# First expert layer: each token only to its two experts, in 15 tiles of slots, and a new order of the instructions

## The chip, the cores and the metric

The kernel runs on one core of one Trainium2 chip. The metric is the time of one execution in microseconds (us), taken on the device. Engines are named as in the profile: PE is TensorE (PEld its weight loads), DVE is VectorE, ACT is ScalarE, POOL is GpSimd, SP is SyncE, whose queue issues most of the transfers.

## The reference, cut to what matters

A decoder of two layers works on 4 sequences of 512 tokens with 128 features, in f32. Its last part has a causal attention and an expert layer, twice. In the first expert layer every token is routed by itself, in the second every sequence as a whole:

```python
def _combine_weights(logits):
    vals, idx = jax.lax.top_k(logits, K)            # K = 2 of E = 8
    w = jax.nn.softmax(vals, axis=-1)
    onehot = (idx[..., None] == jnp.arange(E)).astype(w.dtype)
    return jnp.sum(w[..., None] * onehot, axis=-2)

def _token_moe(h, gw, gb, w1, b1, w2, b2):          # first layer
    cw = _combine_weights(h @ gw + gb)
    out = jnp.zeros_like(h)
    for e in range(E):
        out = out + (gelu(h @ w1[e] + b1[e]) @ w2[e] + b2[e]) * cw[..., e:e + 1]
    return out
```

The hidden width is 512. Only two of a token's eight weights `cw` are not zero.

## The kernel before

**Lanes and stages.** The four sequences run in two lanes: lane 0 takes sequences 0 and 2, lane 1 takes 1 and 3. Each lane has its own buffers and four of the eight PSUM banks, and goes through the stages A (first attention), then twice X0 (cross attention), F0 (a feed-forward by sequence), BU (an attention by sorted bumps), X1 (cross attention), S0 (causal attention), M0 (experts by token), S1 (causal attention), M1 (experts by sequence).

**Order.** Every stage is written five times, once for each engine, as a Python generator whose `yield`s cut it into steps. `weave` merges the two lanes' steps of one engine by a string of bits (`ORDER`): a 0 takes the next step of lane 0, a 1 that of lane 1. So an engine's instructions, with their semaphore waits, stand in one fixed order, and a wait holds up whatever stands behind it on that engine, the other lane's work too. SP's transfers are ordered in the same way. There are 2436 bits for PE.

**M0 before** (`moe_tensor`, `moe_scalar`, `moe_vector`, `moe_pool`; L1617 to L1794). VectorE normalises the tokens (L461), PE turns them (L475), ScalarE applies gain and offset into `ft` (128 features x 512 tokens, L1704), PE makes the logits, and VectorE picks the two best experts of each token (L1741 to L1754) and makes the weights `cw` (zero for the six others). Then all eight experts are applied to all 512 tokens. For an expert there are four *up* products (L1656: 128 columns of the hidden width by 512 tokens), four Gelus of 128x512 (L1714) and 16 *down* products (L1666: for each of four token tiles, four products of 128x128 into one bank). VectorE adds the result to the residual `x`, scaled by the expert's column of `cw` (L1773). All weights of the layer lie in SBUF (`w1`, `w2`). An f32 product is two records in the trace, each with its weight load.

**S0 and S1** (`self_tensor` and its kin). The features are projected, split into three bf16 parts (L486 to L493), parked in DRAM (L513) and read back in a stacked layout (L523). Score banks then go through a ring of three PSUM banks: 44 for the row maxima (L1446, L1448, reduced by VectorE at L1601) and 40 for the exponentials (L1459, L1530), whose diagonals GpSimd cuts (L1559) before the value products (L1471). The keys lie in the low half of `arena`; six rows of it hold ones. Before S0, GpSimd fills that half with zeros and SP writes these rows (L1407); S1 uses them again. The last instruction of S0 on VectorE is the residual sum L1613.

## Time and profile before

| | us |
|---|---|
| median of 3 runs | 1291.0 (1280.56 to 1297.52) |
| the profiled execution | 1293.88 |
| its span | 1292.0, mean granted TensorE clock 0.928 |
| PE busy | 1107.4 (86%) |
| DVE busy | 773.1 (60%) |
| ACT busy | 618.1 (48%) |
| POOL busy | 368.6 (29%) |

Busy times of PE are sums over overlapping records, whose ends are modelled; the distance between the starts of two records tells more. The chain of waits goes back from the last instruction, at each step to what released it. A window gives the busy time of each engine in a stretch of the span. The granted clock is a share of 2.4 GHz: 1.0 is that level, 0.5 is 1.2 GHz.

### The profile page before, as it was taken

Reading aid. Unit: us, or ns where it says so; the run is one execution under the profiler, and the core shown is the slowest. Engines: PE = TensorE matmul, PEld = TensorE weight load, DVE = VectorE, ACT = ScalarE, POOL = GpSimd, SP = SyncE. Lnnn points to the kernel's source line nnn. Section 1 sums busy time; section 2 is a strip of 40 time slices with the busy share of each in tenths; the row PEclk is TensorE's granted clock in tenths of the full one; section 3 lists DMA queues with packets and bytes.
Section 4 is the critical chain, followed back from the end, with each engine's and each line's share of the span. In section 5 each row is a group of like instructions: output and inputs, shape, how many; then the busy total and the mean of one; then the engine's idle time right before and its main releaser. Section 6 shows DMA issues by size and latency. Waiting matters only on the chain.

```text
span 1292.0 us, 20002 instructions
## 1 busy us (share of the span) xinstructions
PE 1107.4 (86%) x7368; PEld 635.7 (49%) x7368; DVE 773.1 (60%) x1984; ACT 618.1 (48%) x1060; POOL 368.6 (29%) x752
## 2 busy tenths in 40 slices
PE   6857768888799999989988877788879999998996
PEld 5754332244344567744465431334334467764455
DVE  2764589974785231487545579985487431278544
ACT  2114438644257643336733346654337753325751
POOL 3031140243344100234412232225344310014421
PEclk9777959998999999999989789999789999999998
DMA  8013000121430000321112200022330000033011
GB/s 265 1 40 79 22 0 1 33 59 37 119 88 4 1 2 1 98 81 22 35 43 68 68 11 1 2 58 64 99 100 7 4 2 1 1 99 99 3 34 49
DMA packets 48791, 58.22 MB, mean 45 GB/s; under 512 B 16589, under 2 KB 41789, under 8 KB 48190
## 3 DMA queue, kind: packets, MB, share of 16 engines
q1 hardware_dynamic: 47830, 56.46, 16.4%
q8 instruction: 59, 0.97, 0.3%
q10 hardware_dynamic: 864, 0.48, 0.1%
q14 instruction: 38, 0.31, 0.1%
HBM read 35.26 MB, written 20.87 MB: 43 GB/s over the span
## 4 chain that ended last, share of the span: by engine, by line
PE 60%; DVE 23%; ACT 5%; issue 5%; POOL 3%; DMA 3%; SPq 1%; ACTq 0%; POOLq 0%; DVEq 0%
PE banks L1666 11%; PE banks L1656 10%; PE banks L1471 5%; PE banks L1459 5%; DVE sb_rmax L1601 4%; PE banks L1446 4%; DVE sb_arena L1391 3%; PE banks L616 2%; DVE sb_arena L1386 2%; PE banks L480 2%; PE banks L956 2%; DVE sb_st L452 2%; ACT sb_arena L1530 2%; PE banks L946 2%; PE banks L687 1%
## 5 line engine op out<-in xcount | busy, mean ns | idle before, releaser
L1601 DVE TENSOR_REDUCE sb_rmax<-banks 128x1 f32<-128x512 f32 (+3 forms) x352 | 206.8, 634 | 82.7 <-PE banks L1448 81.1
L1530 ACT ACTIVATE sb_arena<-banks 128x512 f32<-128x512 f32 x320 | 177.4, 595 | 108.3 <-PE banks L1459 107.3
L1666 PEld LDWEIGHTS banks<-sb_w,sb_arena 128*128 128x128 f32 x1024 | 131.0, 192 | 46.7 <-issue 44.9
L1714 ACT ACTIVATE sb_arena<-banks,sb_b 128x512 f32<-128x512 f32 x128 | 87.5, 687 | 135.3 <-PE banks L1656 134.9
L1559 POOL TENSOR_SCALAR_AFFINE_SELECT sb_arena<-sb_arena 128x256 f32<-128x256 f32 x256 | 99.5, 408 | 169.5 <-ACT sb_arena L1530 168.9
L1446 PE MATMUL banks<-sb_arena,sb_qs 128*128 128x128 bf16 (+3 forms) x512 | 125.3, 311 | 18.1 <-DVE sb_rmax L1601 9.2
L1322 ACT ACTIVATE sb_arena<-banks,sb_negmax 128x512 f32<-128x512 f32 x192 | 115.8, 715 | 41.1 <-PE banks L1267 33.1
L1666 PE MATMUL banks<-sb_w,sb_arena 128*128 128x128 f32 x1024 | 133.5, 275 | 0.0
L1773 DVE SCALAR_TENSOR_TENSOR sb_xall<-banks,sb_region,sb_xall 128x128 f32<-128x128 f32 x160 | 44.9, 342 | 143.9 <-PE banks L1666 143.8
L1656 PE MATMUL banks<-sb_ft,sb_w 128*128 128x512 f32 x256 | 130.2, 599 | 0.1
L1459 PE MATMUL banks<-sb_qs,sb_arena 128*128 128x512 bf16 (+3 forms) x512 | 113.1, 303 | 16.8 <-ACT sb_mrows L577 5.7
L470 POOL TENSOR_SCALAR sb_var<-sb_mv 128x4 f32<-128x4 f32 x40 | 14.1, 353 | 393.5 <-DVE sb_mv L455 393.4
L1035 ACT ACTIVATE sb_arena<-banks 77x512 f32<-77x512 f32 x128 | 71.9, 587 | 49.7 <-PE banks L947 48.7
L1448 PE MATMUL banks<-sb_trib,sb_identb 128*128 128x128 bf16 (+2 forms) x352 | 88.5, 251 | 0.0
L1391 DVE TENSOR_SCALAR sb_arena<-sb_arena,sb_bw 128x2048 f32<-128x2048 f32 x64 | 87.2, 1369 | 1.4
L1471 PE MATMUL banks<-sb_arena,sb_values 128*9 128x256 f32 (+7 forms) x1024 | 87.3, 438 | 0.8 <-POOL sb_arena L1559 0.8
L1446 PEld LDWEIGHTS banks<-sb_arena,sb_qs 128*128 128x128 bf16 x512 | 45.9, 100 | 82.5 <-DVE sb_rmax L1601 34.7
L577 ACT ACTIVATE sb_mrows<-banks 12x512 bf16<-12x512 f32 x64 | 36.7, 575 | 103.3 <-PE banks L568 103.3
L1120 DVE TENSOR_REDUCE sb_rmax<-banks 128x4 f32<-128x308 f32 x128 | 57.2, 472 | 42.6 <-PE banks L937 41.9
L1267 PE MATMUL banks<-sb_arena 128*32 128x512 f32 x512 | 74.6, 657 | 3.3 <-DVE sb_arena L1391 3.0
L1459 PEld LDWEIGHTS banks<-sb_qs,sb_arena 128*128 128x128 bf16 x512 | 39.7, 98 | 59.0 <-ACT sb_arena L1530 17.6
L559 POOL CAST sb_mparts<-sb_negmax 128x16 bf16<-128x16 f32 x64 | 12.6, 197 | 163.4 <-DVE sb_negmax L1129 62.2
(290 smaller groups left out, 1938.2 us busy)
## 6 DMA issues: line engine op xcount, KB each, us to landing
sb_qs<-q_scratch SPq DMA_DIRECT2D x32, 288.0 KB, 4.8
q_scratch<-sb_region SPq DMA_DIRECT2D x16, 384.0 KB, 2.7
sb_arena<-k_scratch SPq DMA_DIRECT2D x16, 288.0 KB, 7.0
sb_arena<-in_chosen SPq DMA_DIRECT2D x8, 514.0 KB, 4.1
sb_w<-in_w SPq DMA_DIRECT2D x2, 2048.0 KB
q_scratch<-sb_region SPq DMA_DIRECT2D x16, 256.0 KB, 2.7
sb_qs<-q_scratch SPq DMA_DIRECT2D x32, 96.0 KB, 2.5
k_scratch<-sb_region SPq DMA_DIRECT2D x8, 384.0 KB, 2.7
```

The source lines that it names most:

```text
L1322: i = nc.scalar.activation(L.dist[h % 3][:, kb, :], (b2_, b3)[h % 2], ACT.Abs, bias=L.zk[:, kb, h:h + 1])
L1391: nc.vector.tensor_scalar(L.dist[h % 3], L.dist[h % 3], bw[:, 1, h:h + 1], bw[:, 1, h:h + 1], ALU.min, ALU.subtract).then_inc(L.sem("hat"), 1)
L1446: nc.tensor.matmul(o[:, i * kl:(i + 1) * kl], L.qs[:, h // 2, t * 128:kl], L.ks[:, key_of(h), 0:kl], start=(i == 0), stop=False)
L1448: nc.tensor.matmul(o[:, 0:nh * kl].rearrange("p (h k) -> p h k", k=kl)[:, :, t * 128:kl], identb[:], trib[:].unsqueeze(1).to_broadcast([12 ...
L1459: i = nc.tensor.matmul(o[:, at:at + S - kb * 128], L.ks[:, key_of(h), kb * 128:(kb + 1) * 128], L.qs[:, h // 2, kb * 128:S], start=(n == 0 ...
L1471: last = nc.tensor.matmul(sums_of(acc, j + g * GROUP)[:, kb * 128:S], values_of(L.values[:, kb, :], g * GROUP + j), L.probs[:, (NK * g + n ...
L1530: nc.scalar.activation(L.probs[:, u % SLOTS, :], bank_of(SELF_ORDER, ring, ("key", u)), ACT.Exp)\
L1559: i = nc.gpsimd.affine_select(out=o, in_=o, pattern=[[0, 2], [1, 128]], compare_op=ALU.is_ge, fill=0.0, base=0, channel_multiplier=-1)
L1601: nc.vector.tensor_reduce(L.rmax[:, t, g * GROUP + h0:g * GROUP + h0 + nh], bank_of(SELF_ORDER, ring, ("max", step))[:, 0:nh * kl] .rearra ...
L1656: nc.tensor.matmul(ups[k % 2], (L.chosen if l else w1)[:, e, at:at + 128], L.ft[:], start=True, stop=True).then_inc(L.sem("up"), 1)
L1666: i = nc.tensor.matmul(downs[o % 2][:, t * 128:(t + 1) * 128], L.hb[:, e % 2, c, t * 128:(t + 1) * 128], second, start=(c == 0), stop=(c = ...
L1714: nc.scalar.activation(L.hb[:, e % 2, c, :], ups[k % 2], ACT.Gelu, bias=L.chosen[:, e, 2 * DFF + c:2 * DFF + c + 1] if l else b1[:, e, c:c ...
```

## The change

M0 gets five programs of its own, `route_sync`, `route_tensor`, `route_scalar`, `route_pool` and `route_vector`; `moe_*` are left to M1. What they do for a sequence:

1. The picks as before. The 512 x 2 choices are then given slots. Each expert has a *home* tile of 128 slots (tiles 0 to 7); what is over 128 goes to *over* tiles (8 to 14), which are handed out to the experts in order. 15 tiles always hold 1024 choices, and all 15 are computed, whatever the routing. The rank of a choice among those of its expert comes from five small bf16 products with a triangle and a matrix of ones (`constants`, loaded into the mask's buffer), its slot from some 16 small VectorE steps.
2. GpSimd writes the normalised rows to a DRAM scratch by 8 indirect transfers (128 rows of 512 bytes each). SP reads the 15 tiles back, 960 KB in two transfers, into the low half of `arena`.
3. PE turns the 15 tiles, ScalarE applies gain and offset (four instructions).
4. For each tile: four up products of 128 columns into one bank, four Gelus of 128x128, four down products into a quarter of a bank. Home and over tiles alternate (0, 8, 1, 9, ...). Home tiles use `w1` and `w2` in SBUF; the weights of an over tile's expert, whose number is computed, are read by SP from DRAM (`spread`, 514 KB each) into a ring of three, the fourth on when the down product of three over tiles before is done.
5. ScalarE copies each full bank of results to SBUF, SP stores it to a second DRAM scratch, GpSimd gathers 2 x 512 rows by 8 indirect transfers, and VectorE adds them, scaled by the two weights of each token (8 instructions of 128x128). The part of the offsets `b2` is added by a product as before.
6. GpSimd fills the low half of `arena` with zeros again after the last down product, and S1's first SP step now waits for that and writes the six rows again, as S0's does.

At the start, SP zeroes both lanes' first scratch from an array of zeros (960 KB each). Several semaphores are shared by name with those of other stages (`SHARED`).

**The order** is new for all engines and all stages (2320 bits for PE). Read off the strings, lane 1 now leads from A on. Around the first pair of M0 the new order is this (steps counted from 0; in M0 on PE, 0 to 4 are the routing's products, 5 to 8 the tile transposes, 9 to 38 the experts):

- PE: lane 1's S0 ends when lane 0 is at step 48 of 138 of its S0; lane 1's M0 steps 0 to 4 stand in lane 0's S0 up to step 87, its tile transposes behind step 121; from M0 step 13 on it has only lane 0's steps 0 to 4 between. Then come lane 0's M0 steps 5 to 38, with lane 1's S1 step 0 behind step 21 and its steps 1 to 3 behind step 23; then lane 1's S1 4 to 44, and after them lane 0's S1 begins.
- SP: lane 0's read of its tiles stands behind lane 1's last store of results. Lane 1's S1 step 0, which waits for the fill, stands before lane 0's fourth fetch of weights. Lane 1's S1 stacks stand behind lane 0's second store, its first row of maxima behind lane 0's last.
- POOL: lane 1's scatters stand between lane 0's S0 steps 50 and 59; then lane 0's scatters, lane 1's gathers and fill, lane 1's S1 steps 0 to 18, lane 0's gathers (in two groups, with lane 1's S1 steps 19 to 29 between) and fill.
- DVE: lane 0's two gathered sums stand behind lane 1's S1 steps 33 and 34.

The core of the diff (buffers, counts, strings and the unchanged routing steps left out):

```diff
+HOME = E
+OVER = 7
+TILES = HOME + OVER
+FETCHED = 3
+TURNS = [(o, n) for n in range(E) for o in (0, 1) if o == 0 or n < OVER]
...
+        def route_sync(sp, L, p):
+
+            def fetch(j):
+                if j >= FETCHED:
+                    sp.wait_ge(*p.at("down", TURNS.index((1, j - FETCHED)) + 1))
+                e = sp.value_load(L.over[0:1, j:j + 1], min_val=0, max_val=E - 1)
+                sp.dma_start(L.fetched[j % FETCHED], A["spread"][:, bass.ds(e, 1), :].rearrange("p a n -> p (a n)"))\
+                    .then_inc(L.sem(f"fetched{j % FETCHED}"), 16)
+
+            def keep(k):
+                sp.wait_ge(*p.at("ycopied", k + 1))
+                y = L.yd.rearrange("(s p) n -> p s n", p=128)
+                for o in range(2):
+                    n = 2 if o == 0 or k < 3 else 1
+                    sp.dma_start(y[:, o * HOME + 2 * k:o * HOME + 2 * k + n, :],
+                                 L.ykept[:, k % 2, o * 256:o * 256 + n * 128].rearrange("p (s n) -> p s n", n=128))\
+                        .then_inc(L.sem(f"kept{k % 2}"), 16)
+
+            yield
+            sp.wait_ge(L.sem("res"), p.base["res"])
+            sp.dma_start(L.constants, A["constants"]).then_inc(L.sem("placed"), 16)
+            yield
+            sp.wait_ge(*p.at("over", 1))
+            fetch(0)
+            yield
+            fetch(1)
+            yield
+            sp.wait_ge(*p.at("moved", 16 * 2 * T))
+            t = L.td.rearrange("(s p) n -> p s n", p=128)
+            sp.dma_start(L.tiles[:, 0:HOME, :], t[:, 0:HOME, :]).then_inc(L.sem("tiles0"), 16)
+            sp.dma_start(L.tiles[:, HOME:TILES, :], t[:, HOME:TILES, :]).then_inc(L.sem("tiles1"), 16)
+            yield
+            sp.wait_ge(*p.at("tturned", 3))
+            fetch(2)
+            for what, n in ((fetch, 3), (fetch, 4), (keep, 0), (fetch, 5), (fetch, 6), (keep, 1), (keep, 2), (keep, 3)):
+                yield
+                what(n)
+
...
+            ranks = downs[1][:, 0:(T + 1) * E].rearrange("p (t e) -> p t e", e=E)
+            nc.tensor.matmul(ranks, L.earlier, L.taken[:], start=True, stop=False)
+            for t in range(T):
+                i = nc.tensor.matmul(ranks[:, t + 1:T + 1, :], L.every,
+                                     L.taken[:, t, :].unsqueeze(1).to_broadcast([128, T - t, E]),
+                                     start=False, stop=(t == T - 1))
+            i.then_inc(L.sem("ranks"), 1)
...
+            def up(n):
+                o, e = TURNS[n]
+                pe.wait_ge(*p.at("xt", 3 + n if n < 2 else 4))
+                if n >= 2:
+                    pe.wait_ge(*p.at("hid", n - 1))
+                if o:
+                    pe.wait_ge(*p.at(f"fetched{e % FETCHED}", 16 * (e // FETCHED + 1)))
+                s = o * HOME + e
                 for c in range(NB):
+                    first = L.fetched[e % FETCHED][:, c * 128:(c + 1) * 128] if o else w1[:, e, c * 128:(c + 1) * 128]
+                    i = nc.tensor.matmul(ups[n % 2][:, c * 128:(c + 1) * 128], first, L.tilest[:, s * 128:(s + 1) * 128],
+                                         start=True, stop=True)
+                i.then_inc(L.sem("up"), 1)
+
+            def down(n):
+                o, e = TURNS[n]
+                pe.wait_ge(*p.at("hid", n + 1))
+                if n == 4:
+                    pe.wait_ge(*p.at("acc", 1))
+                elif n >= 8 and n % 4 == 0:
+                    pe.wait_ge(*p.at("ycopied", n // 4 - 1))
+                at = (o * 2 + e % 2) * 128
+                for c in range(NB):
+                    second = L.fetched[e % FETCHED][:, DFF + c * 128:DFF + (c + 1) * 128] if o else w2[:, e, c, :]
+                    i = nc.tensor.matmul(downs[n // 4 % 2][:, at:at + 128], L.hring[:, n % 3, c, :], second,
                                          start=(c == 0), stop=(c == NB - 1))
+                i.then_inc(L.sem("down"), 1)
+
+            for n in range(TILES + 2):
+                if n < TILES:
+                    yield
+                    up(n)
+                if n >= 2:
+                    yield
+                    down(n - 2)
+
...
+            for n in range(TILES + 2):
+                for c in range(NB if n < TILES else 0):
+                    yield
+                    o, e = TURNS[n]
+                    if n >= 3 and c == 0:
+                        act.wait_ge(*p.at("down", n - 2))
+                    act.wait_ge(*p.at("up", n + 1))
+                    i = nc.scalar.activation(L.hring[:, n % 3, c, :], ups[n % 2][:, c * 128:(c + 1) * 128], ACT.Gelu,
+                                         bias=L.fetched[e % FETCHED][:, 2 * DFF + c:2 * DFF + c + 1] if o else b1[:, e, c:c + 1])
+                    if c == NB - 1:
+                        i.then_inc(L.sem("hid"), 1)
+                k = (n - 5) // 4 if n < TILES + 1 else 3
+                if n >= 5 and (n % 4 == 1 or k == 3):
+                    yield
+                    act.wait_ge(*p.at("down", min(4 * k + 4, TILES)))
+                    if k >= 2:
+                        act.wait_ge(*p.at(f"kept{k % 2}", 32))
+                    w = 512 if k < 3 else 384
+                    nc.scalar.activation(L.ykept[:, k % 2, 0:w], downs[k % 2][:, 0:w], ACT.Copy).then_inc(L.sem("ycopied"), 1)
+
...
+            for t in range(T):
+                yield
+                if t == 0:
+                    pool.wait_ge(*p.at("slots", 1))
+                    pool.wait_ge(sem("zeroed"), 16 * LANES)
+                for k in range(2):
+                    nc.gpsimd.indirect_dma_start(L.td, bass.IndirectOffsetOnAxis(ap=L.slots[:, k, t:t + 1], axis=0),
+                                                 L.nrm[:, t, :], None).then_inc(L.sem("moved"), 16)
+            yield
+            for k in range(2):
+                pool.wait_ge(*p.last(f"kept{k}"))
+            for k in range(2):
+                for t in range(T):
+                    if k or t:
+                        yield
+                    nc.gpsimd.indirect_dma_start(L.got[k][:, t, :], None, L.yd,
+                                                 bass.IndirectOffsetOnAxis(ap=L.slots[:, k, t:t + 1], axis=0))\
+                        .then_inc(L.sem("moved"), 16)
+            yield
+            pool.wait_ge(*p.last("down"))
+            nc.gpsimd.memset(L.ks32, 0.0).then_inc(L.sem("filled"), 1)
+
...
+            dve.wait_ge(*p.at("shared", 1))
+            nc.vector.tensor_tensor(x, tok(downs[1]), x, ALU.add).then_inc(L.sem("acc"), 1)
+            for k in range(2):
+                yield
+                dve.wait_ge(*p.last("moved"))
+                dve.wait_ge(*p.at("acc", k + 1))
+                for t in range(T):
+                    i = nc.vector.scalar_tensor_tensor(out=x[:, t, :], in0=L.got[k][:, t, :], scalar=lm[:, 7 + k, t:t + 1],
+                                                       in1=x[:, t, :], op0=ALU.mult, op1=ALU.add)
+                i.then_inc(L.sem("acc"), 1)
+
...
             if p.kind == "S0":
                 settled(sp, L, p)
-                sp.wait_ge(L.sem("filled"), p.base["filled"])
-                sp.dma_start(edge_rows(L.ks32), A["edges"]).then_inc(L.sem("k_edged"), 16)
             else:
                 sp.wait_ge(L.sem("res"), p.base["res"])
+            sp.wait_ge(L.sem("filled"), p.base["filled"])
+            sp.dma_start(edge_rows(L.ks32), A["edges"]).then_inc(L.sem("k_edged"), 16)
             clear_edges(sp, L)
             yield
```

## Rows read from the trace of the kernel before

**Rows 1.** The page: busy time of each engine, and the share of the span.

```profile
PE 1107.4 (86%) x7368; PEld 635.7 (49%) x7368; DVE 773.1 (60%) x1984; ACT 618.1 (48%) x1060; POOL 368.6 (29%) x752
```

**Rows 2.** The page: the chain that ended last, its shares by line.

```profile
PE banks L1666 11%; PE banks L1656 10%; PE banks L1471 5%; PE banks L1459 5%; DVE sb_rmax L1601 4%; PE banks L1446 4%; DVE sb_arena L1391 3%; PE banks L616 2%; DVE sb_arena L1386 2%; PE banks L480 2%; PE banks L956 2%; DVE sb_st L452 2%; ACT sb_arena L1530 2%; PE banks L946 2%; PE banks L687 1%
```

**Rows 3.** Groups by line: names, shapes, count, busy us, mean ns, idle time before.

```profile
L1666 PE MATMUL banks<-sb_w,sb_arena 128*128 128x128 f32 x1024 | 133.5, 275 | 0.0
L1666 PEld LDWEIGHTS banks<-sb_w,sb_arena 128*128 128x128 f32 x1024 | 131.0, 192 | 46.7 <-issue 44.9 <-ACT sb_arena L1714 1.1
L1656 PE MATMUL banks<-sb_ft,sb_w 128*128 128x512 f32 x256 | 130.2, 599 | 0.1
L1714 ACT ACTIVATE sb_arena<-banks,sb_b 128x512 f32<-128x512 f32 x128 | 87.5, 687 | 135.3 <-PE banks L1656 134.9
L1773 DVE SCALAR_TENSOR_TENSOR sb_xall<-banks,sb_region,sb_xall 128x128 f32<-128x128 f32 x160 | 44.9, 342 | 143.9 <-PE banks L1666 143.8
```

**Rows 4.** Windows: length, busy us of each engine, granted clock, DMA share, GB/s.

```profile
160.00:180.00 20.00, 12.26 (x38) 8.16 (x38) 16.94 (x61) 3.33 (x7) 8.70 (x8) 0.51 0.00 0
410.00:452.00 42.00, 39.73 (x286) 22.83 (x285) 13.79 (x49) 29.96 (x46) 10.83 (x27) 1.00 0.01 3
418.00:557.00 139.00, 137.22 (x851) 96.85 (x851) 45.28 (x151) 62.85 (x92) 16.73 (x32) 1.00 0.09 24
557.00:642.00 85.00, 76.05 (x637) 36.62 (x639) 60.10 (x142) 53.74 (x98) 38.12 (x100) 0.98 0.19 50
```

**Rows 5.** Timeline of TensorE in M0: start, us, line, shapes, count of records.

```profile
541.29 1.05 PE L1666 MATMUL banks<-sb_w,sb_arena 128*128 128x128 f32 x8
542.19 1.02 PE L1656 MATMUL banks<-sb_ft,sb_w 128*128 128x512 f32 x2
543.05 1.05 PE L1666 MATMUL banks<-sb_w,sb_arena 128*128 128x128 f32 x8
```

**Rows 6.** Timeline of VectorE: lane 0 from its S0 sum to M0's picks.

```profile
409.46 0.69 DVE L1613 TENSOR_TENSOR sb_xall<-banks,sb_xall 128x512 f32<-128x512 f32 x1 [0.42 <-PE banks L480]
413.75 1.19 DVE L461 TENSOR_SCALAR sb_nrm<-sb_xall,sb_mv,sb_rstd 128x128 f32<-128x128 f32 x4
418.21 0.19 DVE L1741 TENSOR_TENSOR sb_region<-banks,sb_gate_rows 128x32 f32<-128x32 f32 x1 [2.46 <-PE banks L1645]
421.09 0.16 DVE L1754 TENSOR_TENSOR sb_region<-sb_region 128x4 f32<-128x4 f32 x1
```

**Rows 7.** Timeline of TensorE: the four transposes of lane 1's M0 and what follows.

```profile
457.26 0.60 PE L475 MATMUL banks<-sb_ident,sb_nrm 128*128 128x128 f32 x4
457.70 0.59 PE L1656 MATMUL banks<-sb_ft,sb_w 128*128 128x512 f32 x1
```

**Rows 8.** Timeline of VectorE and SP: lane 1's S1 from norm to last stack.

```profile
527.49 1.11 DVE L461 TENSOR_SCALAR sb_nrm<-sb_xall,sb_mv,sb_rstd 128x128 f32<-128x128 f32 x4 [0.46 <-POOL sb_rstd L471]
543.23 0.89 SPq L523 DMA_DIRECT2D sb_arena<-k_scratch  x2
```

**Rows 9.** GpSimd steps and a VectorE one: by line; ns minimum/median/maximum where three.

```profile
L471 POOL TENSOR_TENSOR sb_rstd<-sb_var,sb_half 128x4 f32<-128x4 f32 x40 | 42.7, 1067 | 3.3
L1077 POOL MEMSET sb_arena<- x4: 3511/3511/3511, 281.4 to 907.2; 128x4096 f32 x4
L559 POOL CAST sb_mparts<-sb_negmax x64: 190/197/203, 105.2 to 1227.6; 128x16 bf16<-128x16 f32 x64
L1593 DVE TENSOR_SCALAR sb_negmax<-sb_rmax x32: 163/166/864, 345.4 to 1226.1; 128x16 f32<-128x16 f32 x32
```

**Rows 10.** DMA issues: count, KB each, median us from issue to landing.

```profile
sb_arena<-in_chosen SPq DMA_DIRECT2D x8, 514.0 KB, 4.1
q_scratch<-sb_region SPq DMA_DIRECT2D x16, 384.0 KB, 2.7
sb_arena<-k_scratch SPq DMA_DIRECT2D x16, 288.0 KB, 7.0
```

**Rows 11.** Groups by line and shape: ScalarE at 256 columns.

```profile
L727 ACT ACTIVATE sb_region<-sb_region 128x256 f32<-128x256 f32 x4 | 1.7, 416 | 24.5 <-DVE sb_region L769 24.5
```

More of the change, by code:

```diff
@@ new lines, in moe_sync @@
+        def moe_sync(sp, L, p):
+            for j in range(2):
+                yield
+                sp.wait_ge(*p.at("pick", j + 1))
+                e = sp.value_load(L.pick[0:1, j:j + 1], min_val=0, max_val=E - 1)
+                sp.dma_start(L.chosen[:, j, :], A["chosen"][:, bass.ds(e, 1), :].rearrange("p a n -> p (a n)"))\
+                    .then_inc(L.sem(f"picked{j}"), 16)
+            yield
+            sp.wait_ge(*p.last("ln"))
+            sp.dma_start(out[p.b].rearrange("(t p) n -> p t n", p=128), xall[:, p.b]).then_inc(L.sem("stored"), 16)
@@ L1647, in moe_tensor @@
+        def moe_tensor(pe, L, p):
+            ups, downs = L.banks[2:4], L.banks[0:2]
+            yield
+            pe.wait_ge(*p.at("ln", T))
+            turn(downs[0], L.nrm).then_inc(L.sem("turned"), 1)
+            yield
+            pe.wait_ge(*p.at("ft", 1))
+            pe.wait_ge(*p.at("zb", 1))
+            for t in range(T):
+                i = nc.tensor.matmul(downs[1][:, t * E:(t + 1) * E], L.zb, gates[:, 2, :], start=True, stop=True)
             i.then_inc(L.sem("logits"), 1)
@@ L1674, in moe_tensor @@
                 up(0, c)
[L1675 removed]
+            for e in range(2):
                 for c in range(NB):
                     yield
[L1678 removed]
+                    if e == 0:
                         up(e + 1, c)
```

328 lines of the change are left out of this document (219 added, 109 removed).

## The prediction

> **What bounds the kernel now.** The page first: TensorE is busy for 1107 of the 1292.0 us of the span [rows 1], and in the chain of waits its two lines of the first expert layer (`moe_tensor`'s down products, L1666, and up products, L1656) are the largest pieces, 11% and 10% of the span [rows 2]. The groups by line tell what they are: 1024 down records of 128 columns and 256 up records of 512, two records to each f32 product [rows 3]. Then the windows, to see whether TensorE really is the limit there: both lanes run M0 at the same time, twice in the program, and in the first of these two windows (418 to 557) TensorE is busy for 137.2 of 139 us at the full granted clock, while VectorE, ScalarE and GpSimd each have over half the time free [rows 4]. So in M0 the number of columns that TensorE streams is the time. The attention stages are different: in 557 to 642, where both lanes are in S1, TensorE is busy for 76 of 85 us [rows 4], and a stage leans on the other lane to fill its waits.
>
> The price of a record is read from starts, not from busy time, since records overlap: eight down records take 0.90 us from 541.29 to 542.19, so 0.112 each, and two up records 0.86 us, so 0.43 each [rows 5].
>
> **What the change removes.** One window holds two M0 stages: 128 up records at 0.43 (55.0 us) and 512 down records at 0.112 (57.3 us), together 112.4 us of TensorE time. After it, each of the 15 tiles takes 4 up and 4 down products of 128 columns: 2 lanes x 15 x 8 products x 2 records = 480 records. Up products now have the shape of the down products (128 columns, one weight load each), so I price them all at 0.112: 53.8 us. That is less than half, though one weight load now serves 128 columns and not 512. The rows bear it out: each L1666 record already has its own load of 0.192 us [rows 3] and still starts 0.112 after the one before it [rows 5], so the load is hidden.
>
> The Trainium skill (TensorE: Matmul & The Clock Gate, The mechanism) says that a weight load overlaps matmuls in flight only when it goes to another row group. By that rule each of the 480 records would carry its load uncovered, 480 x 0.304 = 146 us in a window, 33 more than today's 112; the spacing of L1666 contradicts it, the measurement decides, and it gets no chance.
>
> Added on TensorE: 30 tile transposes (four of today's take 0.44 us from 457.26 to 457.70, so 0.11 each [rows 7]) make 3.3 us, and 10 rank products, bounded by 0.11 each, 1.1 us. So TensorE has 112.4 - 53.8 - 4.4 = 54 us less in a window, 108 us in all.
>
> **What the other engines do.** ScalarE: 64 Gelus of 512 columns at 0.687 [rows 3] become 120 of 128 columns. No row has that size; 256 columns take 0.416 [rows 11], so 128 take between 0.2 and 0.416, and on the line through the two sizes 0.28. Four of them, 1.1 us, are below TensorE's 1.79 us for a tile: covered. VectorE loses 64 of the 0.34 us accumulations [rows 3] in a window and gains 16, with two routing chains of some 20 small steps. GpSimd gets 32 indirect transfers in a window and two 128x4096 fills of 3.5 us [rows 9]; a fill comes after its lane's gathers are issued and before the norm and the projections of S1 are through, so it costs nothing; without that cover, at the head of S1's first SP step, it is 3.5 us in a window for each lane. The 14 weight fetches of 514 KB land 4.1 us after their issue [rows 10] and are asked for three tiles (5.4 us) or more ahead; the zero fill of the scratch runs with the loads of the start.
>
> **The unknown price** is c, what one indirect transfer holds GpSimd's queue. Nothing in the trace is like it. Below, it can hardly be under the smallest GpSimd step, 0.20 us; above, I take the largest, the fill's 3.5 us. I put it at 1.07 us, the mean of the power step [rows 9], which also touches few bytes per partition and is all fixed cost; a train of 8 is 8.6 us. The Trainium skill (DMA: Bandwidth & Descriptors, Latency and other measured facts) gives a transfer from GpSimd about 1 us until its first byte; with 1.0 the time below would be 3 us shorter.
>
> **Where the new waits stand.** SP: lane 1's last store waits for its last expert, and lane 0's tile read is queued behind it; S1's stacks stand behind lane 0's second store, its first row of maxima behind lane 0's last. Lane 0's fourth fetch is queued behind S1's first step, which waits for lane 1's fill: 0.6 + 2.7 + 8.6 + 3.5 = 15.4 us after lane 1's last expert, so it lands at 20.5 with value load and 4.1; it is asked for at 10 + 7 x 1.79 = 22.5, with 2 us to spare. GpSimd: lane 0's gathers wait for its stores, with steps 19 to 29 of lane 1's S1 (splits and cuts) behind them; lane 1's wait behind lane 0's scatters. VectorE: lane 0's gathered sums stand behind 34 steps of lane 1's S1.
>
> **What takes TensorE's place.** The new waits of one window, in the order of the decoded strings:
> 1. From lane 1's sum to its tiles: 11.8 us from the start of the residual sum to the end of the second pick (409.46 to 421.25 [rows 6]), 1 for the ranks, 3.8 for 16 slot steps at the pace of the picks' (12 steps from 418.21 to 421.09, 0.24 each [rows 6]), 8.6 for the scatters, 2.7 to land [rows 10], 6 for reading back 960 KB (between the 4.1 of a 514 KB fetch and twice the 7.0 of a 288 KB stack [rows 10]; nearer the first, as the queue is empty then), 3 for transposes and ScalarE: 37 us. Lane 0's S0 tail runs alone meanwhile. A pair of S1 takes 85 us with TensorE busy for 76 [rows 4], 38 a stage; alone a stage can take no less than 43 and no more than 85; I take 55, so 69% busy. Today that tail has the dense products of lane 0 among it and TensorE at 39.7 of 42 us [rows 4], 95%. 26% of 37 us is 9.6, less 4.8 for lane 1's own routing products (some 43 records at 0.11): **5 us**.
> 2. Lane 0's tile read stands on SP behind lane 1's last store, so behind its last expert. Copy 0.6, read 6, turn 3: **10 us** with nothing else queued for TensorE.
> 3. Lane 1's S1 begins on TensorE after six or so tiles of lane 0. Its input is ready 0.6 + 2.7 (store) + 8.6 + 2.7 + 2.2 (sums) + 4.8 (norm) = 21.6 us after its last expert; the 10 idle and six tiles at 1.79 are 20.7: **1 us**.
> 4. After lane 0's last expert, its S1 can start banks only after those 21.6 us and some 20 more of projections, splits, parking and stacking (from the norm's end at 528.6 to the last stack at 544.1, and its landing [rows 8, 10]). 41 us of S1 of lane 1 alone, at 69% against the 89% of today: **8 us**.
> 5. The clock: where TensorE was busy for 12.3 of 20 us the granted clock was 0.51 [rows 4], that is, at the 1.2 GHz level; in M0 it never fell. Six us of that in a window cost **3 us**.
>
> Together 27 us against 54: 27 us gained in a window, 54 in all. The profiled execution took 1293.88 us for a span of 1292.0, and the median is 1291.0, so the sum carries over to it: 1291 - 54 = **1237 us**, 4.2% less.
>
> **Rivals.**
> *The trains of transfers become the bound (slower).* GpSimd's queue is in order. Three trains of 8 lie open in a window: lane 1's scatters, lane 1's gathers before its S1, lane 0's gathers before its own. Behind the first and the third stand the other lane's causal cuts (L1559), for which its value products wait. Every us of c over 1.07 costs 48 us in all once the fillers are used up. The gain is gone at c = 2.2, and 2% is lost from c = 2.74; at the fill's 3.5 the time is 1354. For it: no row excludes it. Against it: only whole-tile GpSimd steps cost that much [rows 9]. Chance 0.12.
> *GpSimd is held up by VectorE (within 2%).* The negation L1593 takes 0.17 us, but once 0.86 [rows 9], so one of the two can wait for the other. If each of the 48 transfers that lie open loses those 0.7 us, the time is 1237 + 34 = 1271. Against it: during lane 1's scatters VectorE mostly runs reductions out of PSUM. The Trainium skill (SBUF — State Buffer, Who interferes with whom) has the two share one pair of ports as an exclusive lock, which reductions never take on trn2 but copies and scalar steps can. Chance 0.10.
> *A lone S stage fills less than I think (within 2%).* If it is busy for 45% and not 69% (85 us alone), items 1 and 4 grow by 0.24 x 78 = 18.5 us a window: 1237 + 37 = 1274. Chance 0.08.
> *The waits are hidden.* With none of the five, 1291 - 108 = 1183. It is the lower end of the range and part of the forecast's side.
> That the change does not do what it says can be left out: the 15 tiles are written out, whatever the routing.
>
> **Numbers.** Forecast (gain between 30 and 108 us) 0.70; the two middle rivals 0.18; the slow one 0.12. About 2% is what a measurement here can tell from no change. The range goes from 1183 to 1286: the lower end leaves no wait at all, the upper has c at 2.1, past both middle rivals; left out are most of the slow rival and a little below. Faster 0.70, same 0.18, slower 0.12.
>
> **What would show it.** Right: L1656's successor at 128 columns starting every 0.112 us; in M0's windows TensorE's sum down by half; one gap of about 10 us between the lanes' experts ended by the tile read; indirect transfers near 1 us. Wrong: transfers of 2 us and more on GpSimd with L1559 waiting behind them, VectorE steps stretched beside them, or S1's first banks waiting far longer than 41 us; and a time under 1183 would mean that the new order gains something apart from the experts.

## Result, and the profile after

The changed kernel takes 1250.6 us (median of 4 runs, 1248.7 to 1254.8) against 1290.9 of the kernel before on the same chip: 0.970 of its time, 95% interval 0.963 to 0.977. Two later groups of runs gave 0.966 (0.958 to 0.974) and 0.968 (0.963 to 0.972). The gain is 40 us where 54 were forecast. The profiled execution took 1251.1 us for a span of 1249.4, against 1292.0: 42.6 us between the two traces.

Where they lie is read from four stretches, cut at the start of the residual sum with which the leading lane ends S0 (L1613 before, where lane 0 leads in the first window and lane 1 in the second; L1648 after, where lane 1 leads in both) and at the last residual sum of M1. Second and fourth are the two windows that hold M0, S1 and M1. Columns: stretch, its length, busy us (and count) of TensorE, its weight loads, VectorE, ScalarE and GpSimd, granted TensorE clock, DMA share, GB/s. First the kernel before, then the changed one.

```profile
0.00:409.50 409.50, 322.86 (x2089) 178.72 (x2090) 276.88 (x661) 179.71 (x321) 126.90 (x240) 0.87 0.22 59
409.50:697.50 288.00, 269.92 (x1842) 172.61 (x1841) 136.91 (x403) 138.74 (x226) 68.45 (x163) 0.98 0.14 38
697.50:1007.00 309.50, 251.88 (x1648) 116.65 (x1646) 226.36 (x525) 163.03 (x292) 108.74 (x200) 0.91 0.17 44
1007.00:1284.60 277.60, 262.78 (x1794) 167.67 (x1794) 129.88 (x386) 136.66 (x221) 63.22 (x149) 0.98 0.12 33
```

```profile
0.00:405.10 405.10, 318.04 (x2010) 181.55 (x2035) 272.65 (x653) 174.73 (x313) 122.67 (x230) 0.86 0.22 64
405.10:678.80 273.70, 230.68 (x1746) 152.77 (x1757) 130.66 (x392) 137.92 (x301) 108.42 (x202) 0.93 0.32 91
678.80:977.10 298.30, 244.08 (x1585) 114.39 (x1610) 224.71 (x526) 159.79 (x285) 103.36 (x198) 0.90 0.17 46
977.10:1240.40 263.30, 227.79 (x1717) 150.74 (x1728) 126.80 (x384) 136.07 (x297) 104.43 (x196) 0.92 0.30 87
```

Each window is 14.3 us shorter, 28.6 together, and not 54. The two stretches without M0 are 4.4 and 11.2 us shorter, and the forecast had nothing for them. (The tail behind the last row is 1.6 longer.)

A window's length is TensorE's work at the full clock, what the lower clock adds to it, and its idle time. This ledger goes as follows. Idle is length less busy: 18.1 and 14.8 us before, 43.0 and 35.5 after, so 25 and 21 more (forecast: 24). For the clock, take the share that was not granted, times the busy time: 0.02 x 270 and 0.02 x 263 make 5 and 5 us before, 0.07 x 231 and 0.08 x 228 make 16 and 18 after, so 11 and 13 more (forecast: 3). The rest is work: 39 and 35 less busy, plus those 11 and 13, is 50 and 48 less (forecast: 54).

Inside the first window, stage by stage (columns as above):

```profile
405.80:439.70 33.90, 25.21 (x204) 10.68 (x208) 17.81 (x66) 17.77 (x33) 20.61 (x44) 0.90 0.26 80
439.70:476.60 36.90, 36.85 (x338) 34.91 (x336) 12.42 (x57) 25.31 (x74) 11.51 (x17) 1.00 0.46 138
476.60:486.30 9.70, 3.69 (x15) 2.85 (x15) 0.00 (x0) 2.83 (x5) 4.80 (x6) 0.68 0.56 158
486.30:519.20 32.90, 32.32 (x256) 30.97 (x256) 8.62 (x25) 20.90 (x68) 12.92 (x11) 0.94 0.64 187
519.20:567.00 47.80, 34.72 (x217) 15.67 (x221) 34.18 (x73) 17.62 (x29) 26.38 (x44) 0.89 0.33 89
567.00:595.00 28.00, 26.82 (x249) 14.43 (x252) 20.06 (x40) 18.03 (x34) 10.86 (x34) 1.00 0.15 28
```

These are, in order: lane 1's routing beside the tail of lane 0's S0; lane 1's tiles; the gap between the lanes; lane 0's tiles; lane 1's S1 alone; both lanes in S1 until lane 1's sum. With both lanes' experts in it TensorE was full for 139 us before [rows 4]; now two stretches of some 35 us are full, with one lane's experts in each, and between them stand stretches that lean on one lane. The rest of the window, behind the last row, is idle for another 13 us.

The groups by line show the new operations (count, busy us, mean ns, idle time before and its releaser):

```profile
L1789 ACT ACTIVATE sb_arena<-banks,sb_b 128x128 f32<-128x128 f32 x128 | 36.7, 370 | 13.9 <-PE banks L1744 13.9
...
L1744 PE MATMUL banks<-sb_arena,sb_w 128*128 128x128 f32 x256 | 36.6, 289 | 0.5 <-ACT sb_arena L1780 0.5
...
L1758 PE MATMUL banks<-sb_w,sb_arena 128*128 128x128 f32 x256 | 34.0, 276 | 0.0
...
L1816 POOL DMA_INDIRECT tile_scratch<-sb_nrm,sb_cbias x32 | 31.5, 985 | 18.2 <-DVE sb_cbias L1897 10.2 <-issue 8.0
...
L1825 POOL DMA_INDIRECT sb_nrm<-y_scratch,sb_cbias x16 | 15.6, 974 | 45.7 <-DMA y_scratch<-sb_region 42.4 <-issue 3.0
```

They answer [rows 3] and [rows 9]: up products now have the shape of the down products, a Gelu of 128 columns takes 0.37 us, an indirect transfer 0.97 to 0.99.

The gap, in the order of time, on TensorE, SP (DMA issues) and GpSimd (start, us, line, what; in brackets the idle time before and what ended it):

```profile
475.83 0.72 PE L1758 MATMUL banks<-sb_w,sb_arena 128*128 128x128 f32 x5
482.30 3.80 PE L1731 MATMUL banks<-sb_ident,sb_arena 128*128 128x128 f32 x15 [5.75 <-DMA sb_arena<-tile_scratch]
486.33 2.07 PE L1744 MATMUL banks<-sb_arena,sb_w 128*128 128x128 f32 x8 [0.23 <-ACT sb_arena L1780]
```

```profile
472.36 5.62 SPq L1666 DMA_DIRECT2D y_scratch<-sb_region  x4
478.02 0.45 SPq L1681 DMA_DIRECT2D sb_arena<-tile_scratch  x1
```

```profile
466.33 1.09 POOL L1816 DMA_INDIRECT tile_scratch<-sb_nrm,sb_cbias  x1 [3.90 <-DVE sb_cbias L1897]
467.73 0.96 POOL L1816 DMA_INDIRECT tile_scratch<-sb_nrm,sb_cbias  x1 [0.30 <-issue]
...
475.30 0.96 POOL L1816 DMA_INDIRECT tile_scratch<-sb_nrm,sb_cbias  x1 [0.30 <-issue]
...
536.21 0.94 POOL L1825 DMA_INDIRECT sb_q<-y_scratch,sb_cbias  x1 [0.30 <-issue]
537.15 3.53 POOL L1830 MEMSET sb_arena<- 128x4096 f32 x1
540.62 0.53 POOL L1594 TENSOR_SCALAR_AFFINE_SELECT sb_arena<-sb_arena 128x256 f32<-128x256 f32 x1
```

Lane 1's last store is issued by 478.0 and lane 0's tile read goes right behind it; but lane 0's last scatter, too, starts only at 475.3 and lands some 2.4 us later. Two waits end at the same moment.

### The profile page after: what moved, and what is told of

It reads as the page before. It is cut to its first block, busy times and chain, and to the rows that moved or that the text cites. A ratio compares the mean times of both kernels' runs of the same rounds, so it can differ in the third digit from the quotient of the medians.

```text
span 1249.4 us, 19931 instructions
## 1 busy us (share of the span) xinstructions
PE 1020.6 (82%) x7052; PEld 599.4 (48%) x7128; DVE 757.8 (61%) x1964; ACT 608.5 (49%) x1196; POOL 440.1 (35%) x828
## 4 chain that ended last, share of the span: by engine, by line
PE 52%; DVE 23%; issue 7%; POOL 6%; ACT 5%; DMA 5%; SPq 1%; another core or an unknown queue 0%; ACTq 0%; POOLq 0%; DVEq 0%
PE banks L1507 5%; PE banks L1744 5%; PE banks L1758 4%; DVE sb_rmax L1636 4%; PE banks L1495 4%; DVE sb_arena L1427 3%; PE banks L1482 3%; PE banks L1960 2%; DVE sb_arena L1422 2%; PE banks L516 2%; PE banks L992 2%; PE banks L652 2%; PE banks L723 2%; PE banks L982 2%; PE banks L1950 2%
## 5 line engine op out<-in xcount | busy, mean ns | idle before, releaser
L1636 DVE TENSOR_REDUCE sb_rmax<-banks 128x1 f32<-128x384 f32 (+3 forms) x352 | 208.3, 636 | 113.0 <-PE banks L1484 111.2
L1482 PE MATMUL banks<-sb_arena,sb_qs 128*128 128x384 bf16 (+3 forms) x488 | 122.2, 315 | 14.4 <-DVE sb_rmax L1636 4.8
L1495 PE MATMUL banks<-sb_qs,sb_arena 128*128 128x384 bf16 (+3 forms) x492 | 112.5, 312 | 26.1 <-DVE sb_rmax L1636 11.9
L1507 PE MATMUL banks<-sb_arena,sb_values 128*9 128x256 f32 (+7 forms) x1024 | 95.0, 468 | 1.3 <-POOL sb_arena L1594 0.7
L969 PE MATMUL banks<-sb_cbias,sb_identb 128*128 128x308 bf16 x128 | 42.5, 339 | 24.5 <-DMA sb_qs<-q_scratch 16.3
L676 DVE RECIPROCAL sb_sums<-banks 128x32 f32<-128x32 f32 x32 | 11.4, 355 | 65.3 <-PE banks L652 64.6
L1295 PE MATMUL banks<-sb_qs 128*128 128x512 bf16 x60 | 26.3, 438 | 30.0 <-DVE sb_arena L1422 25.7
L1422 DVE TENSOR_REDUCE sb_arena<-banks 128x512 f32<-128x512 f32 x64 | 43.4, 688 | 1.2 <-remote 0.6
L604 PE MATMUL banks<-sb_identb,sb_mparts 128*12 128x128 bf16 x256 | 26.5, 230 | 21.4 <-POOL sb_mparts L598 17.7
```

The lines of the kernel that those rows point to most:

```text
L1422: nc.vector.tensor_reduce(L.dist[h % 3][:, 3, :], b1_.unsqueeze(2), AX, ALU.max, apply_absolute_value=True).then_inc(L.sem("hat"), 1)
L1482: nc.tensor.matmul(o[:, i * kl:(i + 1) * kl], L.qs[:, h // 2, t * 128:kl], L.ks[:, key_of(h), 0:kl], start=(i == 0), stop=False)
L1495: i = nc.tensor.matmul(o[:, at:at + S - kb * 128], L.ks[:, key_of(h), kb * 128:(kb + 1) * 128], L.qs[:, h // 2, kb * 128:S], start=(n == 0 ...
L1507: last = nc.tensor.matmul(sums_of(acc, j + g * GROUP)[:, kb * 128:S], values_of(L.values[:, kb, :], g * GROUP + j), L.probs[:, (NK * g + n ...
L1636: nc.vector.tensor_reduce(L.rmax[:, t, g * GROUP + h0:g * GROUP + h0 + nh], bank_of(SELF_ORDER, ring, ("max", step))[:, 0:nh * kl] .rearra ...
```

## The experiments

Kernels of one group share runs of the kernel before; times are given with the ratio to it and its interval. The yardstick is the changed kernel itself, run again in two groups.

**The yardstick.** No edit.

> The changed kernel as it is, beside the others of this group: the yardstick for differences of a few us. 0.963 to 0.977 of the kernel before.

1248.8 us, 0.966 (0.958 to 0.974).

> The changed kernel as it is, as the yardstick of this group: 0.958 to 0.977 of the kernel before.

1251.3 us, 0.968 (0.963 to 0.972). The three ratios of this one kernel differ by 0.4%, some 5 us, and each interval reaches 0.5 to 0.8% to either side; smaller differences are not told apart below.

**The order alone.** The order strings of all five engines were put together anew: in the stretches without M0 from one kernel, in the windows from the other.

```diff
 # changed kernel, order strings of the five engines
-start .. lane 1's first M0, and end of lane 0's first M1 .. lane 1's second M0: new order
+the same steps in the order of the kernel before
```

> The changed kernel, but its stages ahead of each M0 (from the start to lane 1's first M0, and from the end of lane 0's first M1 to lane 1's second M0) run in the old order; the M0 and S1 stages keep the new one. Theory 'order': of the 42.6 us between the two traces, only 28.6 lie in the two stretches from lane 1's S0 sum to the end of M1 (288.0 to 273.7 us and 277.6 to 263.3); 4.4 lie ahead of the first and 11.2 between them, and they come from the new order of stages that the experts do not touch. Then this run loses them again: 1262 to 1267 us. Theory 'shift': the lanes only stand closer together after the shorter experts, and the old order would profit as well: 1248 to 1255.

1290.5 us, 0.994 (0.990 to 0.998): by the ratios 31 to 37 us are lost, more than either theory gave. The profiled execution is 44.6 us longer than the changed kernel's, and the S0 and S1 sums tell where. In the old order lane 0 leads up to the first M0, in the new window lane 1 does. So the strings put lane 0's whole S0 first (its sum at 418.1), and then TensorE does lane 1's S0 from step 66 and its M0 up to step 19 with nothing of lane 0 between: lane 1's S0 sum comes at 445.1 and not at 405.1, 40.0 us later. That is the price of the seam, and what the order ahead of it is worth can't be read from this run. From lane 1's S0 sum to lane 0's S1 sum it then takes 229.4 us (234.3 in the changed kernel). The stretch from there to lane 1's next S0 sum, in which lane 1 leads in both orders, takes 347.5 us (337.7), and the last window 228.0 us (229.1).

```diff
 # kernel before, order strings of the five engines
-the same two stretches: old order
+the same steps in the new order
```

> The kernel before, dense experts and all, but its stages ahead of each M0 run in the new order. Theory 'order': 11 to 16 us less than before, 1275 to 1280. Theory 'shift': no change, 1288 to 1294.

1318.4 us, 1.017 (1.012 to 1.023): neither. Here the new order leads with lane 1 and the old window with lane 0, so TensorE does lane 0's S0 from step 28 and its M0 up to step 16 in one piece, and the seam costs 30 us (lane 0's S0 sum at 439.8, not 409.5). The windows are as before (from the first S0 sum to the last S1 sum 241.5 and 243.4 us, 243.4 twice before), and the stretch between them, whose seam is easier, is 5.0 us shorter (349.2 against 354.2). So in this stretch, where the two kernels differ by 16.5 us (354.2 against 337.7), the new order was worth 5.0 with the old experts and 9.8 with the new ones, each from one pair of traces; three traces of the changed kernel spread there from 336.0 to 340.1. Counted from the end of M1, as the 11.2 us above are, the two runs give 1.5 and 7.0. The order thus explains a part of what that stretch gained, and the rest is not explained. Nor are the 4.4 ahead of the first M0: in the three traces lane 1's first S0 sum comes at 400.1 to 405.1, a spread as large.

**The fill of S1's keys**, which stands in front of lane 1's cuts and splits at 537 to 541:

```diff
 # route_pool
-            for k in range(2): pool.wait_ge(*p.last(f"kept{k}"))
-            ...8 gathers
-            pool.wait_ge(*p.last("down")); memset(L.ks32)
+            pool.wait_ge(*p.last("down")); memset(L.ks32)
+            for k in range(2): pool.wait_ge(*p.last(f"kept{k}"))
+            ...8 gathers
```

> The changed kernel with the fill of S1's keys ahead of the gathers on GpSimd, where it runs while the gathers wait for the last store. Theory 'fill on the path': lane 0's fill runs from 537.2 to 540.7 in front of lane 1's splits of the maxima, and TensorE waits 3.76 us for them; with the fill gone from there the wait shrinks by 3.5 and a part of the low clock behind it goes too: 3.5 to 5 us in a window, 1241 to 1244. The prediction's step ('the fill costs nothing'): 1250 to 1252.

1250.2 us, 0.965 (0.960 to 0.970), inside the yardstick. The fill moved as meant, and the splits came earlier (GpSimd, then TensorE):

```profile
518.65 3.51 POOL L1820 MEMSET sb_arena<- 128x4096 f32 x1 [10.07 <-PE banks L1758]
...
538.23 0.20 POOL L595 CAST sb_mparts<-sb_negmax 128x16 bf16<-128x16 f32 x1
```

```profile
531.50 0.58 PE L604 MATMUL banks<-sb_identb,sb_mparts 128*12 128x128 bf16 x4 [3.85 <-POOL sb_mparts L598]
...
540.95 0.39 PE L604 MATMUL banks<-sb_identb,sb_mparts 128*12 128x128 bf16 x4 [2.03 <-DVE sb_rmax L1636]
```

TensorE's second wait fell from 3.76 to 2.03 us and now ends with VectorE's maxima. Lane 1's S1 sum stands 189.8 us behind its S0 sum, 189.9 in the changed kernel. 'Fill on the path' falls.

**The tile read ahead of the store:**

```diff
 # order of SP, both windows
-lane 1: keep(3)   lane 0: tile read
+lane 0: tile read   lane 1: keep(3)
```

> The changed kernel with lane 0's tile read ahead of lane 1's last store on SP. The prediction's step 2 (the read is held up by standing behind that store, and so behind lane 1's last expert): the read goes as soon as lane 0's rows lie in the scratch, and the idle time of 5.8 us ahead of lane 0's transposes shrinks by several us: 1238 to 1247. Theory 'latency': lane 0's last scatter ends on GpSimd at 476.3 and lands about 2.4 us after its start, just when the read is issued anyway (478.0), so the wait is that for lane 0's own routing: 1249 to 1253.

1265.9 us, 0.978 (0.973 to 0.983): slower by some 10 to 16. The idle time ahead of the transposes fell from 5.75 to 5.16 us only, as 'latency' says: the read now waits for the scatters. The rest is the price of lane 1's store behind it. Counted from lane 1's S0 sum (403.0 here, 405.1 in the changed kernel) its gathers and its fill come 4.3 us later, and with them S1's first SP step, behind which lane 0's fourth fetch is queued:

```profile
479.48 3.80 PE L1731 MATMUL banks<-sb_ident,sb_arena 128*128 128x128 f32 x15 [5.16 <-DMA sb_arena<-tile_scratch]
...
501.05 1.76 PE L1744 MATMUL banks<-sb_arena 128*128 128x128 f32 x8 [4.57 <-DMA sb_arena<-in_spread]
```

That is the fetch for which the prediction counted 2 us to spare. In the second window the fetches cost 0.9 us, and TensorE waits 3.9 us for lane 1's norm instead (0.9 in the changed kernel).

**TensorE kept busy in the gap:**

```diff
 # route_tensor, ahead of lane 0's first tile transposes
+                if k == 0 and L.u == 0:
+                    for _ in range(6):
+                        nc.tensor.matmul(ups[0], ident[:], w1[:, 0, 0:512], start=True, stop=True)
```

> The changed kernel with six products of 512 columns that nobody reads, in front of lane 0's tile transposes in both windows: about 5.2 us of TensorE work (12 records at 0.43) in an idle time of 5.8. Theory 'clock': the granted clock fell to the 1.2 GHz level at 480.0, after the gap's first 3.4 us, and stayed there to 490.3, so that 15 transposes took 3.8 us and the first 24 up records 4.8 instead of 2.7; with TensorE busy in the gap the stretch from 482.3 to 490.3 loses some 4 us in each window: 8 us less than the changed kernel. Theory 'chain': what ends the lane's stage is its fetches and its own chain, and the clock's loss there is hidden: 0 to 2 us less.

1250.9 us, 0.966 (0.958 to 0.973): nothing. The clock did as the first theory says: it stayed at 2.4 GHz in the gap and behind it (granted clock 1.0 from 427.9 to 526.9), and the 15 transposes took 2.7 us with their waits, not 3.8:

```profile
471.56 5.32 PE L1729 MATMUL banks<-sb_w,sb_ident 128*128 128x512 f32 x12
477.48 1.09 PE L1735 MATMUL banks<-sb_ident,sb_arena 128*128 128x128 f32 x8 [0.61 <-DMA sb_arena<-tile_scratch]
479.10 1.12 PE L1735 MATMUL banks<-sb_ident,sb_arena 128*128 128x128 f32 x7 [0.52 <-DMA sb_arena<-tile_scratch]
...
494.42 1.13 PE L1748 MATMUL banks<-sb_arena 128*128 128x128 f32 x8 [2.17 <-DMA sb_arena<-in_spread]
```

The last row tells where the time went: lane 0 came sooner and met its fourth fetch 2.17 us too early. So both at once, fill ahead of the gathers (no late fetch) and the six products:

> The changed kernel with the fill of S1's keys ahead of the gathers and with the six unread products in the gap. The fill alone gave 0.9652 of the kernel before, against 0.9699 of the changed kernel in another group; if both gains are real they add: 5 us for the fill and 0 to 8 for the gap, 5 to 13 us less than the changed kernel.

1248.3 us, 0.965 (0.958 to 0.972): within the yardstick again. No fetch is late by over 0.6 us, but now TensorE waits for lane 1's norm:

```profile
497.49 0.66 PE L512 MATMUL banks<-sb_ident,sb_nrm 128*128 128x128 f32 x4 [1.27 <-DVE sb_nrm L498]
```

**TensorE kept busy in S1:** the same kind of products, three ahead of each of the first two transposes of the maxima of lane 1.

```diff
 # turn_max
+            if p.kind == "S1" and L.u == 1 and g < 2:
+                for _ in range(3):
+                    nc.tensor.matmul(dst, ident[:], w1[:, 0, 0:512], start=True, stop=True)
             pe.wait_ge(*p.at("mparts", g + 1))
```

> The changed kernel with three products of 512 columns that nobody reads (6 records at 0.43, 2.6 us) in each of the two waits of lane 1's S1 for its splits of the maxima (3.46 and 3.76 us of idle TensorE at 527.5 and 538.5; the same in the second window). Theory 'clock': behind these two waits the granted clock stood at the 1.2 GHz level from 531.2 to 534.6 and from 541.5 to 548.3, which cost TensorE 1.7 and 2.6 us of work in the stretch where lane 1's S1 runs alone; with the waits filled these 4.3 us come back in each window, 6 to 9 us less than the changed kernel. Theory 'chain': the stretch is paced by the maxima, exponentials and cuts on the other engines, and the clock is hidden: 0 to 2 us less.

1253.9 us, 0.967 (0.963 to 0.972): nothing. Only the first wait was filled; in the second the products themselves waited for VectorE and ran late:

```profile
527.12 2.84 PE L604 MATMUL banks<-sb_w,sb_ident 128*128 128x512 f32 x6 [0.20 <-DVE sb_rmax L1639]
530.29 0.39 PE L607 MATMUL banks<-sb_identb,sb_mparts 128*12 128x128 bf16 x4 [0.34 <-POOL sb_mparts L598]
...
539.62 4.17 PE L604 MATMUL banks<-sb_w,sb_ident 128*128 128x512 f32 x6 [2.34 <-DVE sb_rmax L1639]
```

So it tests half of what it was meant to; that half brought no gain.

**No scatters:**

```diff
 # route_pool
-                for k in range(2):
-                    nc.gpsimd.indirect_dma_start(L.td, ...slots[:, k, t:t + 1]..., L.nrm[:, t, :], None)
 # route_sync
-            sp.wait_ge(*p.at("moved", 16 * 2 * T))
+            sp.wait_ge(*p.at("slots", 1))
```

> Left out: the 32 scatters of tokens into the tiles, which then hold zeros; SP reads the tiles as soon as the slots are known. Theory 'latency': a train of 8 scatters takes 10 us of GpSimd (0.96 and 0.30 to the next, 466.3 to 476.3), and both lanes' tiles wait for theirs. Lane 0's idle time of 5.8 us and the low clock behind it (4 us) go, and lane 1's tiles come 10 us earlier, into a stretch of 33.9 us in which TensorE is idle for 8.7: 10 to 18 us less in a window, 20 to 36 less than the changed kernel. Theory 'hidden': TensorE has other work for most of it: less than 10 in all.

1247.0 us, 0.962 (0.954 to 0.969): some 5 us less than the changed kernel of its group, within the intervals, so 'hidden'. But for lane 0 the reason is not that TensorE had other work. The gap is as long as ever, now for SP's order alone:

```profile
469.15 5.62 SPq L1666 DMA_DIRECT2D y_scratch<-sb_region  x4
474.81 0.45 SPq L1681 DMA_DIRECT2D sb_arena<-tile_scratch  x1
```

```profile
479.03 3.80 PE L1731 MATMUL banks<-sb_ident,sb_arena 128*128 128x128 f32 x15 [5.68 <-DMA sb_arena<-tile_scratch]
```

**No transfers at all**, with the read ahead of lane 1's last two stores and the fill in the place of the gathers:

```diff
 # as without scatters, and in route_pool
-                    nc.gpsimd.indirect_dma_start(L.got[k][:, t, :], None, L.yd, ...)
 # order of SP
-lane 1: keep(2) keep(3)   lane 0: tile read
+lane 0: tile read   lane 1: keep(2) keep(3)
 # route_vector: the sums wait for the last stores instead of the gathers
-                dve.wait_ge(*p.last("moved"))
+                dve.wait_ge(*p.last("kept0"))
+                dve.wait_ge(*p.last("kept1"))
```

> Left out: all 64 indirect transfers (tiles hold zeros, the gathered sums take what lies in their buffers); lane 0's tile read stands ahead of lane 1's last two stores on SP, and the fill of the keys runs in the place of the gathers. Without scatters alone the read still stood behind the last store, and with the read alone moved the scatters held it; here neither does. Theory 'two waits of one length': lane 0's gap (9.7 us with the low clock behind it) closes, lane 1's sums come 10 us sooner and GpSimd is free for lane 1's splits (7 us): 10 to 13 us less in a window, 20 to 26 less than the changed kernel. Theory 'the order is the limit': TensorE's written order places lane 1's norm and projections behind a fixed number of lane 0's tiles and lane 1's tiles behind the tail of lane 0's S0, so waits move from one place to the next: less than 10 us in all.

1216.0 us, 0.941 (0.936 to 0.945): 35 us less, more than either theory. Lane 1's S1 sum comes 172.9 us behind its S0 sum (189.9), in the second window 185.4 (202.2): 17 us each.

**The gathers put back** into that kernel, behind the fill, which stays ahead of them:

> As the run without transfers, which took 0.9406 of the kernel before against 0.966 to 0.970 of the changed kernel (some 35 us less), but with the 32 gathers back. Left out: the 32 scatters. So lane 0's gap is closed (the read stands ahead of lane 1's last stores and waits for no scatter), lane 0's fetches are not held by lane 1's fill, and only the gathers stand between a lane's stores and its sums. Theory 'additive': the gap is worth its 9.7 us in a window, the gathers the other 7: 1230 to 1236 us, 0.950 to 0.955. Theory 'lane 1's chain': when lane 0's tiles come sooner, TensorE meets lane 1's norm and projections 10 us of gathers too early and waits there, as it waited 1.27 us for the norm when the gap was merely filled; then most of the 35 us belongs to the gathers: 1240 to 1248 us, 0.958 to 0.964.

1245.0 us, 0.962 (0.958 to 0.966): 'lane 1's chain' by its time. The gap is closed, and TensorE goes from lane 1's last product to lane 0's transposes without a stop; 16 us later it stands still for 7.5 us:

```profile
472.27 1.06 PE L1758 MATMUL banks<-sb_w,sb_arena 128*128 128x128 f32 x8
473.17 1.09 PE L1731 MATMUL banks<-sb_ident,sb_arena 128*128 128x128 f32 x8
...
496.37 1.12 PE L511 MATMUL banks<-sb_ident,sb_nrm 128*128 128x128 f32 x4 [7.54 <-DVE sb_nrm L497]
```

The norm ends at 496.3 there; without gathers the same step stands at 480.39:

```profile
480.39 1.11 DVE L497 TENSOR_SCALAR sb_nrm<-sb_xall,sb_mv,sb_rstd 128x128 f32<-128x128 f32 x4 [1.47 <-POOL sb_rstd L507]
```

So of the 35 us of the transfers about 28 (0.962 less 0.941, of 1293 us) belong to the gathers, given that the gap is closed; closing the gap alone is worth 5 to 10 by the ratios, within the intervals. TensorE's waits in the first window (us in total, times, longest) show two ways in which the gathers cost time. First with the gathers put back, then without transfers:

```profile
PE banks L511 <- DVE sb_nrm L497: 7.5, 1, 7.5
PE banks L604 <- POOL sb_mparts L598: 3.3, 1, 3.3
PE banks L604 <- DVE sb_rmax L1636: 1.7, 2, 1.5
```

```profile
PE banks L604 <- DVE sb_rmax L1636: 1.3, 3, 0.9
```

One is lane 1's chain: experts, store, 8 gathers, sums, norm, projections, stacks. The other is GpSimd's queue: lane 0's gathers, which wait for their stores, stand in front of the splits of lane 1's maxima, for which L604 waits 5.0 us with gathers and 1.3 without. How the 28 us divide between the two is not shown, as no run leaves out one lane's gathers alone. Closing the gap by itself only moves TensorE's wait along lane 1's chain. (Some 2 us of the 7.5 belong to the fill ahead: the gathers begin behind it at 477.2, and without gathers the sums, which wait for the same stores, begin at 475.2.)

## Why the prediction was right, and where it was not

**Removed work: right in its price, somewhat large in its sum.** In the chain of waits, eight records of 128 columns stand 0.89 us apart, 0.112 each, as the prediction took from [rows 5]:

```profile
449.18 0.89 PE banks L516 x8
450.07 0.89 PE banks L1744 x8
450.96 0.89 PE banks L1758 x8
```

The weight loads, 0.2 us each, stay hidden for the up products too. By the rule of the Trainium skill (TensorE: Matmul & The Clock Gate, The mechanism) each would have added its 0.2 us, and no row shows that. The ledger gives 50 and 48 us less work in a window, 54 forecast. Part of the difference may be in the ledger, as TensorE's busy time holds the tail of the last record ahead of every wait, and there are more waits now. That was not tried.

**ScalarE: too low, and covered as said.** A Gelu of 128 columns took 0.37 us, not 0.28: 1.48 for a tile against TensorE's 1.79.

**c: the term was small.** One transfer holds the queue for 0.96 us, near the 1.07 taken; but between two of them stand 0.30 us, so a train of 8 took 9.9 us (466.33 to 476.26), not 8.6. At 1.25 in all it is far from the 2.2 at which the gain is gone. The Trainium skill (DMA: Bandwidth & Descriptors, Latency and other measured facts) has about 1 us until the first byte of such a transfer. That is another span than the time on the queue; of the first scatter, which starts at 420.9, the trace has no packet before 422.7, 1.8 us later.

**The five waits.** (1) Lane 1's routing was put at 37 us with TensorE 69% busy; it took 33.9 at 74%. (2) The gap was put at 10 us and is 9.7, of which 6.0 are idle; the other 3.7 are its 15 transposes, which the prediction's sum of added work holds as well (1.7 us, counted twice). The reason was half of it. The prediction put it down to SP's queue behind lane 1's last store, and the last scatter lands at the same time: moving the read, or leaving out the scatters, took away next to none of it, and both together all of it. (3) Lane 1's S1 start, put at 1 us: TensorE did not wait for it in the first window, since the gap had made room for it, but it is the chain that takes over as soon as the gap closes (1.27 us with the gap filled, 7.54 with it gone). (4) The lone S1 was put at 41 us at 69%, and is 47.8 at 73%: lane 0's sums end 22 us behind its last expert (519.2 to 541.6), not 16.8, for the longer train, the splits of lane 1 in the middle of it, and stores that landed 6.3 to 6.8 us after their issue, not 2.7. (5) **The clock failed**: 3 us forecast, 11 and 13 in the ledger. The prediction allowed for one slow stretch in a window; the rows show it at 0.90, 0.68, 0.94 and 0.89 in four of the six stages. Sum of (1) to (4): 24 forecast, 25 and 21 measured as idle time. By place it fits less well: in the first window TensorE is idle for 15 us up to lane 0's last expert, 2 before, so 13 more where (1) to (3) have 16; and for 28 behind it, 16 before, so 12 more where (4) has 8. The two misses offset each other.

**What was costed at nothing.** The fill: right, within what these runs tell. The fourth fetch with 2 us to spare: borne out; with lane 1's fill 4.3 us later TensorE stood still for it. **That the stages outside the windows keep their time failed**: they gave 14 of the 42.6 us (15.6 less the tail's 1.6), and a part of the 11.2 in the middle stretch came from the new order, which the prediction had at nothing there. Without them the time would have been near 1264, inside the range but 27 us from the forecast and not 14. So 1237 came nearer than its working earned.

**The rivals.** The trains as the bound did not come at this price, but two of the places it named are where the time is: lane 1's gathers before its S1, and lane 0's among lane 1's splits; the gathers are worth 28 us. VectorE did not hold up GpSimd: the longest scatter took 1.24 us, the median 0.96. A lone S stage was busy for 73%, not 45%. The waits were not hidden. What paces S1 while it is alone stays open in part: neither the fill nor a filled wait changed the time, and with the gathers left out as well its waits for the splits went from 5.0 to 1.3 us.

## What to carry to other kernels

Write a window as work, idle time and clock, each with its forecast: here the sum of the idle time was right, the clock was not, and a total alone would have hidden it. When a wait is found, ask which second wait ends at the same moment: here taking away either one gave next to nothing or cost over 10 us, and taking away both moved the wait to the next link. An order that is written out for one set of latencies fits only these: when one of them changes, the wait moves along. Price a link by removing it together with those that end with it.

## What the hardware showed beside it

Successive indirect transfers of 128 rows of 512 bytes started 1.25 us apart on GpSimd's queue, of which 0.30 show no wait for anything. After TensorE had stood idle from 476.6, the granted clock went to 1.2 GHz at 480.0 and stayed there to 490.3, into a stretch in which TensorE was already full again: 15 transposes took 3.8 us and, with the idle time filled by products that nobody read, 2.7.
